# Near slots of a routed expert stage: joins split operation by operation, rows loaded in five pieces, products in two PSUM banks of their own

**Profile.** One profiled execution on the slowest core, in us unless ns is written; L12 is line 12 of the kernel. 1 busy time (PEld: TensorE's weight loads), 2 busy tenths in 40 slices (PEclk: granted clock), 3 DMA queues, 4 the chain that ended last, 5 costly groups with the idle time before them and its releaser, 6 DMA issues.

```text
span 896.0 us, 16979 instructions
## 1 busy us (share of the span) xinstructions
PE 865.8 (97%) x5399; PEld 769.9 (86%) x5399; DVE 743.0 (83%) x1688; ACT 541.4 (60%) x1247; POOL 326.5 (36%) x398
## 2 busy tenths in 40 slices
PE   5999999999999999999999999999999999999986
PEld 5778888888888888888888988999988888889875
DVE  6687888888888888878878888888888989888667
ACT  4477666666666666664566666666666666665451
POOL 3454222222222222232434444444422223576554
PEclk9999999999999999999999999999999999999999
DMA  7000620000000000210000000000000000452483
GB/s 247 7 12 12 227 68 14 12 12 12 12 12 12 12 12 12 78 35 7 1 25 13 14 12 13 13 12 13 13 13 13 13 12 19 133 180 72 149 270 105
DMA packets 36649, 43.08 MB, mean 48 GB/s; under 512 B 3060, under 2 KB 33814, under 8 KB 36502
## 3 DMA queue, kind: packets, MB, share of 16 engines
q1 hardware_dynamic: 34216, 35.94, 12.5%
q0 software_dynamic: 2304, 6.29, 2.2%
q10 hardware_dynamic: 64, 0.02, 0.0%
HBM read 32.02 MB, written 15.20 MB: 53 GB/s over the span
## 4 chain that ended last, share of the span: by engine, by line
PE 88%; DVE 5%; DMA 2%; ACT 2%; issue 2%; POOL 1%; SPq 0%; DVEq 0%; ACTq 0%; POOLq 0%
PE ps_t L1065 13%; PE ps_s L954 8%; PE ps_s L958 8%; PE ps_s L955 8%; PE ps_o L946 7%; PE ps_o L950 7%; PE ps_o L947 7%; PE ps_m L958 3%; PE ps_m L954 3%; PE ps_m L955 3%; PE ps_m L946 3%; PE ps_m L950 3%; PE ps_m L947 3%; PE ps_o L1075 1%; DMA slot_rows<-slot_rows_dram 1%
## 5 line engine op out<-in xcount | busy, mean ns | idle before, releaser
L1425 ACT ACTIVATE pt_hi<-ps_t 128x512 fp32r<-128x512 f32 (+2 forms) x320 | 171.0, 534 | 124.5 <-PE ps_t L1065 124.0
L1475 ACT ACTIVATE probs<-ps_s,neg_max 128x128 f32<-128x128 f32 (+7 forms) x256 | 190.1, 743 | 79.7 <-DVE neg_max L1857 77.3
L1866 DVE TENSOR_TENSOR pt_lo<-ps_t,pt_hi 128x512 fp32r<-128x512 f32 (+2 forms) x320 | 192.3, 601 | 12.9 <-ACT pt_hi L1425 9.1
L1857 DVE TENSOR_REDUCE neg_max<-ps_s 128x1 f32<-128x128 f32 (+7 forms) x256 | 192.4, 752 | 3.7
L705 POOL TENSOR_TENSOR q_lo<-raw,q_hi 128x512 fp32r<-128x512 f32 x60 | 77.5, 1292 | 312.1 <-ACT q_hi L1425 312.0
L1065 PE MATMUL ps_t<-ident,probs 128*128 128x128 f32 x1152 | 188.6, 272 | 0.9 <-DVE pt_lo L1866 0.9
L1065 PEld LDWEIGHTS ps_t<-ident,probs 128*128 128x128 f32 x1152 | 141.9, 141 | 20.7 <-DVE pt_lo L1866 4.9
L954 PE MATMUL ps_s<-k_hi,q_hi 128*128 128x512 f32 (+2 forms) x354 | 148.5, 420 | 2.4 <-ACT probs L1475 2.4
L1904 DVE SCALAR_TENSOR_TENSOR acc<-ps_m,rsum,acc 128x256 f32<-128x256 f32 x256 | 111.4, 476 | 16.3 <-PE ps_m L958 15.6
L958 PE MATMUL ps_s<-k_hi,q_lo 128*128 128x512 f32 (+2 forms) x354 | 123.4, 348 | 0.0
L1851 DVE TENSOR_TENSOR ps_s<-ps_s,mask 128x128 f32<-128x128 f32 x256 | 75.6, 295 | 57.1 <-PE ps_s L958 49.5
(11 more groups left out here) (311 smaller groups left out, 1714.8 us busy)
## 6 DMA issues: line engine op xcount, KB each, us to landing
slot_out_dram<-y_slot SPq DMA_DIRECT2D x38, 128.0 KB, 1.9
wq_raw<-in_L_attn_wq_dram SPq DMA_DIRECT2D x32, 128.0 KB, 2.3
wo_raw<-in_L_attn_wo_dram SPq DMA_DIRECT2D x32, 128.0 KB, 2.0
wkv_raw<-in_L_attn_wkv_dram SPq DMA_DIRECT2D x2, 1024.0 KB, 6.4
acc<-in_L_attn_x_dram SPq DMA_DIRECT2D x2, 1024.0 KB, 15.6
we_raw<-in_L_ffn_expert_w_dram SPq DMA_DIRECT2D x1, 2048.0 KB, 8.4
slot_rows<-slot_rows_dram SPq DMA_DIRECT2D x2, 1024.0 KB, 7.6
slot_rows_dram<-in_L_attn_x_dram SPq DMA_DIRECT2D x1, 1920.0 KB, 16.0
```

The lines of the kernel that those rows point to most:

```text
L1425: return nc.scalar.activation(dst, src, ACT.Copy, scale=scale)
L1475: nc.scalar.activation(probs[par][:, prob_offset(i):prob_offset(i) + w], ps_s[:, i % 2, col:col + w], ACT.Exp, bias=neg_max[:, par, i:i + ...
L1857: nc.vector.tensor_reduce(neg_max[:, par, i:i + 1], ps_s[:, i % 2, col:col + w], AXIS_X, ALU.max, negate=True).then_inc(max_set, 1)
L1866: nc.vector.tensor_tensor(pt_lo[:, q % PT, lo:CH], ps_t[:, q % 2, lo:CH], pt_hi[:, q % PT, lo:CH].bitcast(F32), ALU.subtract).then_inc(pt_ ...
```

**Timings so far.**

| what | value |
| --- | --- |
| median of three runs | 897.04 us |
| profiled execution, its time | 897.89 us |
| profiled execution, its span | 896.0 us |
| TensorE matmul busy | 865.8 us (97%) |
| VectorE busy | 743.0 us (83%) |
| ScalarE busy | 541.4 us (60%) |
| GpSimd busy | 326.5 us (36%) |
| granted TensorE clock, mean | 0.997 |

**Computes.**

```python
h = _layernorm(x, axis=-1) * (1 + cb) + sb
gate_logits = xf @ gate_w.T
top_vals, top_idx = jax.lax.top_k(gate_logits, 2)
w = jax.nn.softmax(top_vals.astype(jnp.float32), axis=-1).astype(x.dtype)
y_all = jnp.einsum('td,eod->teo', xf, expert_w) + expert_b[None, :, :]
y_sel = jnp.take_along_axis(y_all, top_idx[:, :, None], axis=1)
out = jnp.sum(y_sel * w[:, :, None], axis=1)
x = x + gb * out
```

**Change tried.** Four things are changed. The near rows are loaded in five pieces (slots 0-1, 2-4, 5-7, 8-10, 11-14) with two under way, where there were three pieces (0-2, 3-8, 9-14), the second issued behind the landing of the first. The near slots' products go to the banks `ps_o` and `ps_m`, where they shared banks with the late tiles' pairs, so that the pairs of tile 1 behind them no longer wait for the slots' results to be read; three pairs of tile 1, not two, stand ahead of the near slots. The three operations of each join are dealt out over the near slots, 4 for every 3 slots, where a whole join was done at chosen slots. For the banks' sake the near tiles' gate and rank products go to another bank, the last two projections of attention come one slot later, and the late tiles' transposes, gates and hidden rows move by one to three slots in the order of the first 23.

```diff
-JOIN_AT = {0: 0, 3: 1, 5: 2, 8: 3, 10: 4, 13: 5}
-DENSE_EARLY = 2
+JOIN_OPS = 3
+DENSE_EARLY = 3
+NEAR_PIECES = [0, 2, 5, 8, 11]
...
+def joins_by(i):
+
+    return max(0, 4 * i // 3)
...
         def slot_bank(s):
 
-            return kv_bank(s % 2)
+            return kv_bank(s % 2) if s < SLOTS else (ps_o, ps_m)[s % 2]
...
-            return ps_m if u < HALF else kv_bank(3)
+            return kv_bank(3) if u < HALF else ps_m
...
-            for i, (lo, hi) in enumerate(((0, 3), (3, 9), (9, SLOTS1))):
-                if i == 1:
-                    sp.wait_ge(slots1_in[0], 16)
-                sp.dma_start(slot_rows1[:, lo:hi, :], slot1_v[:, lo:hi, :]).then_inc(slots1_in[i], 16)
+            for i, lo in enumerate(NEAR_PIECES):
+                hi = (NEAR_PIECES + [SLOTS1])[i + 1]
+                if i >= 2:
+                    sp.wait_ge(slots1_in[(i - 2) % 3], 16 * ((i - 2) // 3 + 1))
+                sp.dma_start(slot_rows1[:, lo:hi, :], slot1_v[:, lo:hi, :]).then_inc(slots1_in[i % 3], 16)
...
-                if s in (SLOTS, SLOTS + 1):
-                    pe.wait_ge(mixed, LATER_MIXES)
+                if s == SLOTS:
+                    pe.wait_ge(late["logits_set"], 1)
                 elif s >= 2:
                     pe.wait_ge(slot_out, s - 1)
...
                     if e2 == 1:
-                        pe.wait_ge(late["logits_set"], 1)
+                        pe.wait_ge(rank_set, 1)
                     if e2 == 2:
                         pe.wait_ge(slot_out, SLOTS)
-                elif d == 1 and e2 >= DENSE_EARLY:
-                    pe.wait_ge(slot_out, ALL_SLOTS)
                 else:
...
-            turn_after = {2: 0, 3: 1, 5: 2, 7: 3, 10: 4, 12: 5, 14: 6, 16: 7}
-            gate_after = {4: 0, 5: 1, 7: 2, 9: 3, 13: 4, 15: 5, 17: 6, 19: 7}
+            turn_after = {2: 0, 3: 1, 5: 2, 7: 3, 11: 4, 13: 5, 15: 6, 17: 7}
+            gate_after = {4: 0, 5: 1, 7: 2, 9: 3, 15: 4, 17: 5, 19: 6, 20: 7}
...
-                    if d == 1 and e2 < DENSE_EARLY:
-                        turn_slot(SLOTS + e2)
+                    if d == 1 and 0 < e2 < DENSE_EARLY:
+                        turn_slot(SLOTS + e2 - 1)
...
-                if s in (11, 13, 15, 17):
-                    hidden2((s - 11) // 2)
+                if s in (13, 16, 17, 18):
+                    hidden2((13, 16, 17, 18).index(s))
...
             for s in range(SLOTS, ALL_SLOTS):
                 if s + 2 < ALL_SLOTS:
                     slot_lower(s + 2)
-                if s - SLOTS in JOIN_AT:
-                    join(JOIN_AT[s - SLOTS])
-            mix(1, {5: 6}, range(2 * DENSE_EARLY, EXPERTS))
+                for o in range(joins_by(s - SLOTS), joins_by(s - SLOTS + 1)):
+                    join_part(*divmod(o, JOIN_OPS))
+            join_part(6, 2)
+            mix(1, {}, range(2 * DENSE_EARLY, EXPERTS))
+            finish(1)
             hidden2_lo(3)
-            finish(1)
-            mix(2, {3: 7, 7: 8})
+            join(7)
+            mix(2, {3: 8})
             mix(3, {3: 9, 5: 10})
```

More of the change, by code:

```diff
@@ L591, in _ @@
                 store_slot(s)
-                if s - 1 in JOIN_AT:
-                    store_joined(JOIN_AT[s - 1])
+                for j in range(joins_by(s - 1) // JOIN_OPS, joins_by(s) // JOIN_OPS):
+                    store_joined(j)
             store_joined(6)
@@ L1145, in turn_slot @@
                 else:
-                    if s - SLOTS in (0, 3, 9):
-                        pe.wait_ge(slots1_in[(0, 3, 9).index(s - SLOTS)], 16)
+                    if s - SLOTS in NEAR_PIECES:
+                        i = NEAR_PIECES.index(s - SLOTS)
+                        pe.wait_ge(slots1_in[i % 3], 16 * (i // 3 + 1))
                     row = slot_rows1[:, s - SLOTS, :]
@@ L1347, in gate @@
                 pe.wait_ge(late_read, u + 1)
-                if u == 0:
+                if u == HALF:
                     pe.wait_ge(y_add, 4 * B * HEADS)
@@ L1360, in rank_again @@
                 pe.wait_ge(tables_set, 8)
-                pe.matmul(ps_m[:, 0:(HALF + 1) * EXPERTS], every1[:, :], n_before[:, :, :].rearrange("p n e -> p (n e)"),
+                pe.matmul(kv_bank(3)[:, 0:(HALF + 1) * EXPERTS], every1[:, :], n_before[:, :, :].rearrange("p n e -> p (n e)"),
                           start=True, stop=False)
-                pe.matmul(ps_m[:, 0:HALF * EXPERTS], earlier1[:, :], n_both[:, :, :].rearrange("p n e -> p (n e)"),
+                pe.matmul(kv_bank(3)[:, 0:HALF * EXPERTS], earlier1[:, :], n_both[:, :, :].rearrange("p n e -> p (n e)"),
                           start=False, stop=True).then_inc(rank_mm, 1)
@@ L1397, in _ @@
                 slot_product(s, first_e[s])
-                if s in (0, 2):
+                if s in (1, 3):
                     pe.wait_ge(y_add, n * 4 + 2 + s // 2)
@@ L1629, in read_rank @@
                 act.wait_ge(rank_mm, 1)
-                nc.scalar.activation(n_rank[:, :, :].rearrange("p n e -> p (n e)"), ps_m[:, 0:(HALF + 1) * EXPERTS],
+                nc.scalar.activation(n_rank[:, :, :].rearrange("p n e -> p (n e)"), kv_bank(3)[:, 0:(HALF + 1) * EXPERTS],
                                      ACT.Copy).then_inc(rank_set, 1)
@@ L1703, in _ @@
                     read_rank()
-                if s in (16, 17):
-                    hidden2_hi(s - 16)
-                if s == 20:
+                if s in (16, 18):
+                    hidden2_hi((s - 16) // 2)
+                if s == 21:
                     read_logits(late, 2 * HALF)
-                if s == 22:
-                    gap_exponential(late)
+            gap_exponential(late)
             slot_finish(SLOTS - 1)
@@ L1720, in _ @@
                     slot_finish(s - 1)
-                if s - SLOTS in JOIN_AT:
-                    weigh_first(JOIN_AT[s - SLOTS])
+                for o in range(joins_by(s - SLOTS), joins_by(s - SLOTS + 1)):
+                    if o % JOIN_OPS == 0:
+                        weigh_first(o // JOIN_OPS)
             slot_finish(ALL_SLOTS - 1)
-            weigh_first(6)
             hidden2_hi(3)
@@ L2323, in mix, with join_part @@
                         join(joins[e])
-            def join(j):
+            def join_part(j, k):
                 par, i = j % 2, j % NT
@@ L2329, in join @@
                                     (picked1, near["weight"], row_of["gb1"], acc[:, NT + i, :]))
[L2330 to L2339, removed]
+                if k == 0:
+                    dve.wait_ge(first_part_set, j + 1)
+                    nc.vector.scalar_tensor_tensor(both_parts[:, par, :], src[:, 1, i, :], w[:, 1, i:i + 1],
+                                                   first_part[:, par, :], ALU.mult, ALU.add).then_inc(join_step, 1)
+                elif k == 1:
+                    dve.wait_ge(join_step, 2 * j + 1)
+                    nc.vector.tensor_tensor(both_parts[:, par, :], both_parts[:, par, :], gate,
+                                            ALU.mult).then_inc(join_step, 1)
+                else:
+                    if j >= 2:
+                        dve.wait_ge(joined_done[par], 16 * (j // 2))
+                    dve.wait_ge(join_step, 2 * j + 2)
+                    nc.vector.tensor_tensor(joined[:, par, :], both_parts[:, par, :], x1, ALU.add).then_inc(joined_set, 1)
+            def join(j):
+                for k in range(JOIN_OPS):
+                    join_part(j, k)
             n = B * HEADS - 1
@@ L2350, in _ @@
                     near_scale(1)
+                if s == 1:
                     add_projection(n, 1, B - 1, 1, 0)
-                if s == 1:
                     statistics(3)
                 if s == 2:
-                    add_projection(n, 1, B - 1, 1, 1)
                     near_scale(2)
@@ L2358, in _ @@
                     near_scale(3)
+                    add_projection(n, 1, B - 1, 1, 1)
                 if 4 <= s < 8:
@@ L2374, in _ @@
                     near_places(2)
-                if s in (18, 19):
-                    hidden2_lo(s - 18)
-                if s == 21:
+                if s in (18, 20):
+                    hidden2_lo((s - 18) // 2)
+                if s == 22:
                     best_two(late)
                     best_index(late)
-                if s == 22:
                     picks_of(late)
@@ L2385, in _ @@
             finish(0)
+            hidden2_lo(2)
+            mix(1, {}, range(2, 4))
             slot_lower(SLOTS)
-            hidden2_lo(2)
             slot_lower(SLOTS + 1)
-            mix(1, {}, range(2, 2 * DENSE_EARLY))
+            mix(1, {}, range(4, 2 * DENSE_EARLY))
             for s in range(SLOTS, ALL_SLOTS):
```

**Effect.** Run time stayed within half a per cent, down by 0.27%.

| | before | after |
| --- | --- | --- |
| median | 897.51 us (16 runs) | 895.24 us (16 runs) |
| ratio after to before | | 0.9973, 95% interval 0.9963 to 0.9982 |
| profiled span | 896.0 us | 894.2 us |
| first slot product to the end of the span | 87.45 us | 85.14 us |
| first slot product to the start of TensorE's last pair | 78.07 us | 74.82 us |

The kernel is faster by 0.27%, about 2.4 us. The first slot product begins at 808.55 us before and 809.06 us after; in all the traces of this study it lies between 806.9 and 810.2 us, though nothing ahead of it differs. So traces are compared from there on.

The account below looks back on a forecast made before the run. TensorE was taken to bound the kernel, so its idle time counts: 2.9 us (row waits) + 0.5 (wait for slots' results) - 0.2 (stores) = 3.2 us faster, giving 893.8 us, range 891.5 to 896.4 us.

Parts of the forecast that it names:

- What it took off for the stores: Near slots: with DMA engines 85% busy, TensorE's wait for the store ring may stay or grow; 0.2 us taken off.
- TensorE's gain nearly whole: End of the kernel: should show the 3.2 us sum nearly whole, since VectorE's last mixes follow TensorE.
- its two waits for near rows: TensorE at the near slots: waits of 1.24 and 1.68 us for the first two pieces should go, 2.9 us.
- the smaller first piece, the second under way at once, and the pair ahead: Near-row loads: first rows there by 850 us, needed about 850.8 us; the extra pair gives about 1.6 us of products.
- The 0.5 us that TensorE waited ahead of the first pair behind the near slots: Behind the near slots: the wait for all slots' results ahead of tile 1's next pair goes, about 0.5 us.
- VectorE's load: Near slots: 11.56 us of work in 16.80 us, joins add about 0.9 us; called tight.
- The near slots' products ended 1.5 us sooner: Last near slot: ends about 1.5 us earlier because the extra pair is done ahead; its gathers come in time.

**Why the prediction was right, and where it missed.**

The time before was 897.51 us and the time after 895.24 us, 2.4 us less by the ratio of 0.9973 (0.9963 to 0.9982). The prediction gave 893.8 us, 3.2 us less than a time before of 897.04 us, with a range of 891.5 to 896.4 us. It had the direction and the main cause right and the time within its range, and put the gain about a third too high. What it took off for the stores was too little, the end did not show TensorE's gain nearly whole, and the new order of the first 23 slots had no term; in part these cancelled.

**The cause.** The prediction said that TensorE bounds the stage and that its two waits for near rows, 1.24 and 1.68 us, would go. Both went. They are the main cause of the gain: with three pieces, two pairs ahead and the old order of the first 23 slots put back together, while the banks and the dealt-out joins stayed, TensorE's waits were back (1.06 us for the first rows, and 1.26 us in two waits until the second piece had come, at 855.28 us) and the kernel took as long as before, ratio 1.0001 (0.9988 to 1.0015). The rest of what came back with them, 0.6 us, is in the first 23 slots.

**How the rows come in time.** The prediction named the smaller first piece, the second under way at once, and the pair ahead. That was borne out with the old order of the first 23 slots: the rows were issued as late as before (38.20 us behind the first slot product, before 38.23), and TensorE did not wait for them at all. Three pieces in turn, with pair and new order kept, left waits of 0.93 and 1.44 us and a ratio of 0.9984 (0.9975 to 0.9994); three pieces and two pairs ahead, with the new order, left 0.83 and 0.98 us for rows and 0.9992 (0.9979 to 1.0005). In the trace of the former the rows were issued 38.59 us behind the first slot product, about as late as in the one with no wait, so at that issue time the five pieces are needed. In the trace with the whole change they were issued at 36.55 us; how much three pieces would leave then, 0.3 to 1.5 us by an estimate from these traces, no run shows. The ratios, 0.9984 against 0.9973, have overlapping intervals. Whether the smaller pieces or the second one under way matter more, and what the pair does beside five pieces, was not tried.

**A term that was left out.** The prediction's sum had no term for the new order of the first 23 slots, that is, it was taken as worth nothing. TensorE's idle time there fell from 0.43 + 0.66 us to 0.33 + 0.16 us, and the near rows were issued 1.7 us sooner, which the five pieces did not need in order to be in time. With the old order alone put back the 0.60 us were there again, the waits in the near slots were 0.32 us longer, and the end came 1.02 us later in the trace, ratio 0.9989 (0.9980 to 0.9999).

**The banks.** The 0.5 us that TensorE waited ahead of the first pair behind the near slots was to go, and the 0.47 us did. It was also gone with the banks kept and pieces, pair and order put back, but there the wait for a slot's result was 1.63 us and not 0.65 us, and the time was that of before. What the banks are worth by themselves is not shown.

**What was given back in the near slots.** The prediction took 0.2 us off for the stores. TensorE's wait for a slot's result grew from 0.65 to 0.97 us, and 0.93 us for a low part were new, 1.25 us in all. This term was mis-sized by a factor of six. VectorE's load was named as tight, but not what stopped it: a join's last operation waited 1.91 us for the store of an earlier join out of the same one of two buffers. With four buffers this wait was gone and the ring of four store buffers cost 1.87 us instead of 0.97 + 0.93 us; with whole joins again it was 1.35 + 0.50 us. The time hardly moved: ratios 0.9975 (0.9962 to 0.9989) and 0.9977 (0.9962 to 0.9991). So more buffers for joins do not help. That the three sums, 1.90, 1.87 and 1.85 us, are so alike is in part chance: with the same near slots and only a step of the tail moved from GpSimd to VectorE, it was 0.48 + 0.84 us. A reading that fits is that stores are slow while the DMA engines are busy, 81 to 84% in the near slots of these four traces, and that one slow store or another is waited for; it is not shown, as a kernel with fewer bytes to move there was not tried.

**The end.** The prediction said the end would show TensorE's gain nearly whole. TensorE's last pair started 3.25 us sooner after the first slot product, the end came 2.31 us sooner; 0.94 us was lost behind TensorE. That the 3.25 us agrees with the predicted 3.2 us is luck: the 0.60 us of the first 23 slots, which had no term, and half a microsecond that is not idle time made up for the 1.25 us given back in the near slots, where 0.2 us was foreseen. The idle times by themselves give 5.13 - 2.39 = 2.74 us; of the rest, 0.30 us is TensorE's busy time in the near slots (16.73 us before, 16.43 us after). For the same products at the full clock that was anything from 16.3 to 16.9 us in the other traces, so this part need not come from the change, and the rest is open. The near slots' products ended 1.5 us sooner after the first slot product, as predicted, and the first gather of their results was issued 0.90 us sooner (65.13 us behind it, before 66.03).

VectorE lost the time: the three operations of a join took 1.05, 0.84 and 0.78 us, where 0.42 to 0.48 us is usual, while GpSimd did three operations on tiles of the same size; before, the join beside GpSimd's three took 0.47, 0.85 and 0.43 us. That is 2.67 against 1.75 us, 0.92 us more, as much as was lost. With GpSimd's three on VectorE the join took 0.48, 0.43 and 0.43 us, and the tail was 0.72 us shorter, though VectorE had more to do; the ratio to the kernel before was 0.9963 (0.9950 to 0.9976). The Trainium skill says in "SBUF — State Buffer", under "SBUF: two separate sides", that a VectorE operation with two SBUF inputs and a GpSimd operation that reads SBUF hold a shared pair of ports in turn, each for its whole length. The trace agrees in the main: the slow operations all have two inputs in SBUF, and a mix beside GpSimd with one input in PSUM took 0.47 us. It does not account for the longest: the operation of 1.05 us began at 883.29 us, 0.64 us ahead of GpSimd's first at 883.93 us, and should by that rule have been done before it (though the profile's spans on GpSimd are rough).

**What to carry to other kernels.**

Where one engine is busy from end to end, list its idle times one by one, before and after: two removed waits of 2.9 us turned into 2.3 us at the end, and what came in and went out between the two had, but for half a microsecond, a row each: a left-out term of 0.60 us, 1.25 us given back to stores and low parts, 0.94 us lost in the tail. Rows that a pipeline needs in order can be hidden by smaller pieces, the first one smallest and the next under way at once; here that held even when they were issued late. Before adding a buffer where a wait shows, ask what will be waited for next: here two more buffers moved the stop and did not shorten it. And when the tail moves up, look at what another engine now does beside it.

**What was not expected of the hardware.**

- TensorE's granted clock fell to 0.57 on average from 853 to 856 us in the kernel with three pieces, two pairs ahead and the new order, that is to its lower level of 1.2 GHz for most of it. It had stood still for 0.83, 1.08 and 0.98 us within 6.5 us. The products of a slot then began 0.21 us apart and not 0.12 us. The kernel before, with 1.24 and 1.68 us in nearly the same stretch, and the one with the old order as well, with 1.06, 1.08 and 0.18 us, kept the full clock in their profiled executions. So a wait may cost more than its length, but need not; what decides it is open. The Trainium skill says in "TensorE: Matmul & The Clock Gate", under "Part 1: The HAM clock gate", that 1.2 GHz is the level of rest and that activity lifts it; these are the two levels seen here, and the fall behind stops agrees. No run here shows why like stops in the two other traces left the clock up.
- The eight scatters of near rows were issued within 9.1 to 9.3 us in every trace, but the loads behind them started 2.4 us after the last issue with the whole change (845.61 against 843.20 us) and 4.4 us with three pieces (847.08 against 842.67 us). The pieces are not the reason, as the loads stand behind the scatters: with five pieces and whole joins it was 4.2 us (846.83 against 842.62 us).
